# Turning the weights of an eight-headed attention in 32x32 blocks on VectorE, with two smaller changes in the layers before it

### Which function is being tuned?

```python
def layer2(x, adj):                      # additive scores
    lr = leaky(x @ U2[:, None] + x @ W2[None, :], 0.2)          # b, i, j, 64
    scores = where(adj > 0, einsum('bijc,c->bij', lr, yita), -1e12)
    agg = leaky(softmax(scores, 2) @ x, 0.2)
    return leaky((agg + (1 + beta) * x) @ linW.T + linb, 0.2)

def layer3(x, adj):                      # rank-one scores
    s = x @ W1 + b1
    logits = leaky((s @ a1)[:, None, :] + (s @ a2)[:, :, None], 0.01)
    return elu(softmax(where(adj > 0, logits, -9e15), axis=1) @ s)

def layer4(x, edges):                    # 8 heads of 64
    q, k, v = (x @ Wq + bq, x @ Wk + bk, x @ Wv + bv)           # b, m, h, d
    scores = einsum('bmhd,bnhd->bhmn', q, k) / 8 + edge_bias[edges]
    scores = where(edges > 0, leaky(scores, 0.2), -1e9)
    out = einsum('bhmn,bnhd->bmhd', softmax(scores, -1), v)
    return out.reshape(b, m, 512) @ Wp + bp
```

### What was edited?

In the fourth layer the weights are turned on VectorE in 32x32 blocks, SBUF to SBUF; the turns on TensorE and the copies out of PSUM go. Weighing is done once for a tile and all its eight heads, with 32 rows of contraction in each of four row tiles and two heads' halves of the sum in two column tiles; x comes a second time by DMA in an order that fits the blocks. The scores lie in three single banks and come in halves of 512 keys. All scores are negated, so that a minimum replaces the maximum and its negation; the sum over heads, the residual and the normalisation go to GpSimd. The mask is bf16. In the second layer a product with 128 equal columns of weights makes the key term on all partitions at once, and GpSimd adds it to the mask. In the third layer the fold writes into the accumulator's own banks.

```diff
@@ second layer
+                elif what == "key_rows":
+                    last = pe.matmul(psA[:, :], w["u"], B2[0:C, g % 2, i * HALF:(i + 1) * HALF], start=True, stop=True)
-            def add_key_term(k):
...
-                for h in range(n // HALF):
-                    pe.matmul(psS[k % 2][:, h * HALF:(h + 1) * HALF], w["ones"], T3[:, g % 2, h * HALF:(h + 1) * HALF],
-                              start=True, stop=False)
+                gp.tensor_tensor(mask[:, k % 2, :], mask[:, k % 2, :], TB[:, row, :], ALU.add).then_inc(mask_ready, 1)
@@ third layer
-                    last = pe.matmul(psA[:, t // 4, t % 4 * C:(t % 4 + 1) * C], ret[:, t * P:(t + 1) * P], fold,
+                    last = pe.matmul(psR[b % 2][:, t * C:(t + 1) * C], ret[:, t * P:(t + 1) * P], fold,
                                      start=True, stop=True)
@@ fourth layer, TensorE
+            def scores(k, half):
...
+                at = 4 * k + 2 * half
+                if at >= 2:
+                    pe.wait_ge(leaky_ready, at - 1)
+                for e in range(2):
+                    rows = slice(C * e, C * e + C)
+                    last = pe.matmul(psS[(at + e) % 3][:, :], Q[rows, t % 2, h, :],
+                                     xT[rows, b % 2, half * HALF:(half + 1) * HALF], start=True, stop=True)
-            def turn(k, e):
...
-                        last = pe.transpose(psT[:, side, j * P:(j + 1) * P], Z[:, k % 3, e, at:at + P], ident)
-            def weigh(k):
...
-                        last = pe.matmul(psO[C * e:C * e + C, h, :], X[:, at:at + C],
-                                         PT[:, k % 2, e, j * P:(j + 1) * P], start=j == 0, stop=j == tiles - 1)
+        STEPS = {0: (0, 4), 1: (4, 7), 3: (7, 10), 4: (10, 13), 5: (13, 16)}
+        def weigh_steps(i, gap):
+            m, c = divmod(2 * i + gap - 11, 2 * PAIRS)
+            return [(m, *STEPS[c])] if 0 <= m < T and c in STEPS else []
+            def weigh(m, first_step, end):
...
+                for step in range(first_step, end):
+                    for a in range(4):
+                        rows = slice(32 * a, 32 * a + 32)
+                        for e in range(2):
+                            at = 2 * step + e
+                            last = pe.matmul(psO[C * e:C * e + C, a, 0:32 * HEADS], Xr[rows, b % 2, at * C:(at + 1) * C],
+                                             ZT[rows, m % 3, at, :], start=step == 0, stop=step == blocks // 2 - 1)
-                    for h in range(PAIRS):
-                        last = pe.matmul(psA[:, h * P:(h + 1) * P], OT[:, m % 2, h, :], w["Wvp"][:, h, :],
+                    for h in range(HEADS):
+                        last = pe.matmul(psA[:, h * C:(h + 1) * C], OT[:, h, :], w["Wvp"][:, h, :],
                                          start=True, stop=True)
+            for i in range(U + 3 * PAIRS):
+                for gap in range(2):
+                    if i < U:
+                        scores(i, gap)
+                    for piece in weigh_steps(i, gap):
+                        weigh(*piece)
+                    for job in aux_jobs(i, gap):
+                        aux(job)
@@ fourth layer, ScalarE
-                act.activation(Z[:, k % 3, e, :], psS[:, e, :], ACT.Prelu, bias=bias[:, b % 2, head:head + 1],
-                               scale=w["scale"], alpha=GAT_SLOPE).then_inc(leaky_ready, 1)
+                act.activation(Z(k, e)[:, half * HALF:(half + 1) * HALF], psS[(4 * k + 2 * half + e) % 3][:, :], ACT.Prelu,
+                               bias=bias[:, b % 2, head:head + 1], scale=-HEAD_SLOPE * w["scale"],
+                               alpha=1.0 / HEAD_SLOPE).then_inc(leaky_ready, 1)
-                act.activation(PT[:, k % 2, e, 0:HALF], psT[:, 0, :], ACT.Copy).then_inc(copied_low, 1)
@@ fourth layer, VectorE
-                dve.tensor_copy(PT[:, k % 2, e, HALF:n], psT[:, 1, :]).then_inc(copied_high, 1)
+                dve.transpose(ZT[:, m % 3, :, at:at + 32], Z(k, e).rearrange("p (b i) -> p b i", i=32)).then_inc(turned, 1)
...
+                if 1 <= i <= U:
+                    turn(i - 1, 0)
...
+                if i < U:
+                    masked_min(i, 0)
+                    masked_min(i, 1)
+                if 1 <= i <= U:
+                    turn(i - 1, 1)
@@ fourth layer, GpSimd
+            def add_heads(m):
...
+                gp.tensor_tensor(part[:, 0:4 * C], prod[:, 0:4 * C], prod[:, 4 * C:8 * C], ALU.add).then_inc(halved, 1)
...
+                gp.tensor_tensor(y[:, m % 2, :], part[:, 7 * C:8 * C], X[:, m * C:(m + 1) * C], ALU.add).then_inc(y_ready, 1)
```

More of the change, by code:

```diff
@@ L120, in make_mask @@
                 gp.nop(nofuse=True)
-                gp.tensor_scalar(mask[:, k % 2, :], adj_in[:, k % 2, :], NEG, -NEG, ALU.mult,
-                                 ALU.add).then_inc(mask_ready, 1)
+                m, row = k - nb * tiles, k // tiles % 2
+                if m < 0:
+                    gp.tensor_scalar(mask[:, k % 2, :], adj_in[:, k % 2, :], NEG, -NEG, ALU.mult,
+                                     ALU.add).then_inc(mask_ready, 1)
+                    return
+                gp.tensor_scalar(mask[:, k % 2, :], adj_in[:, k % 2, :], NEG, -NEG, ALU.mult,
+                                 ALU.add).then_inc(mask_made, 1)
+                if m % tiles == 0:
+                    gp.wait_ge(aux_out, done("key_rows", k // tiles, 1))
+                gp.wait_ge(mask_made, m + 1)
+                gp.tensor_tensor(mask[:, k % 2, :], mask[:, k % 2, :], TB[:, row, :], ALU.add).then_inc(mask_ready, 1)
             def inverse_deviation(g):
@@ L213, in hidden_group @@
                                          hidden[:, (k * GROUPS + p) % SLOTS, q, h * HALF:(h + 1) * HALF],
-                                         start=p == 0 and layer == 0, stop=p == GROUPS - 1)
+                                         start=p == 0, stop=p == GROUPS - 1)
                 last.then_inc(hid_used, 1)
-            def add_key_term(k):
[L218 to L221, removed]
-                for h in range(n // HALF):
-                    pe.matmul(psS[k % 2][:, h * HALF:(h + 1) * HALF], w["ones"], T3[:, g % 2, h * HALF:(h + 1) * HALF],
-                              start=True, stop=False)
             for job in projection(0):
@@ L273, in aux @@
                     act.activation(A2[:, g % 2, :], psA[:, :], ACT.Copy).then_inc(aux_out, 1)
[L274 to L279, removed]
+                elif what == "key_rows":
+                    if g >= nb + 2:
+                        act.wait_ge(mask_ready, (g - 1) * tiles)
+                    act.activation(TB[:, g % 2, half], psA[:, :], ACT.Copy).then_inc(aux_out, 1)
                 else:
@@ L488, in _ @@
                 pe.matmul(psR[:, h:h + 1], wqT[:, h, 0:C], wkT[:, h, C:C + 1], start=True, stop=True)
-                pe.matmul(psW[side, pair * C:(pair + 1) * C], wvT[:, h, 0:C], wp[:, h, :], start=True, stop=True)
+                for g in range(2):
+                    pe.matmul(psW[C * g:C * g + C, h * C:(h + 1) * C], wvT[:, h, 0:C], wp[:, h, :], start=True, stop=True)
             pe.wait_ge(spread, 2)
@@ L505, in _ @@
             dve.tensor_copy(w["Rq"], psR[:, 0:HEADS])
[L506 to L511, removed]
+            dve.tensor_copy(w["Wvp"], psW[:, :].rearrange("p (h c) -> p h c", c=C))
+            dve.scalar_tensor_tensor(out=edge, in0=psE[:, 0:HEADS], scalar=w["scale"], in1=edge, op0=ALU.mult,
+                                     op1=ALU.add).then_inc(biased, 1)
+            dve.wait_ge(biased, 1)
+            dve.tensor_scalar(w["edge"], edge, -HEAD_SLOPE, None, ALU.mult)
+            dve.tensor_tensor(w["row"], psK[:, 0:C], bp, ALU.add)
 def heads_layer(nc, adj, out, w, X, buf, small, ident, nb, n):
     tiles = n // P
+    blocks = n // 32
     SLOTS_B = tiles * PAIRS
@@ L519, in heads_layer @@
     T = nb * tiles
[L520 to L524, removed]
+    Q, xT, bias, Xr, Zs = buf["Q"], buf["xT"], buf["bias"], buf["Xr"], buf["Z"]
+    adj_in, mask, ZT, OT, prod = buf["adj_in"], buf["mask"], buf["ZT"], buf["OT"], buf["prod"]
@@ L525, in heads_layer @@
+    part, y, yn, den, low, rden = buf["part"], buf["y"], buf["yn"], buf["den"], buf["low"], buf["rden"]
+    stats, mv, vare, rstd, halfc = buf["stats"], buf["mv"], buf["vare"], buf["rstd"], small[:, 8:9]
+    Z = lambda k, e: Zs[2 * (k % 3) + e]
     with ExitStack() as ctx:
         sem = lambda s: ctx.enter_context(nc.semaphore("m3" + s))
-        psS = ctx.enter_context(nc.psum_tensor("m3S", [P, 2, n], F32))
-        psT = ctx.enter_context(nc.psum_tensor("m3T", [P, 2, HALF], F32))
-        psO = ctx.enter_context(nc.psum_tensor("m3O", [P, PAIRS, P], F32))
+        psS = [ctx.enter_context(nc.psum_tensor(f"m3S{i}", [P, HALF], F32)) for i in range(3)]
+        psO = ctx.enter_context(nc.psum_tensor("m3O", [P, 4, HALF], F32))
@@ L530, in heads_layer @@
         psA = ctx.enter_context(nc.psum_tensor("m3A", [P, HALF], F32))
[L531 to L536, removed]
```

(174 more changed lines are left out.)

237 lines of the change are left out of this document (76 added, 161 removed).

### Where does the old version spend its time?

The page is one execution under the profiler, slowest core; times in us unless marked ns, Lnnn a source line. Parts: engine busy times, 40 slices in busy tenths (PEclk is TensorE's granted clock), DMA queues, the critical chain, the costliest instruction groups (busy, mean ns, idle before and its releaser), DMA issues. The chain is left out here.

```text
span 6057.8 us, 131997 instructions
## 1 busy us (share of the span) xinstructions
PE 5889.8 (97%) x53828; PEld 2701.6 (45%) x53828; DVE 5202.7 (86%) x8890; ACT 5284.7 (87%) x6081; POOL 649.8 (11%) x441
## 2 busy tenths in 40 slices
PE   8999999999999999999999999987799999999999
PEld 2333333333333333333333333334577766767766
DVE  8999999999999999999999999966577777777777
ACT  8999999999999998999989899967588888888887
POOL 0000000000000000000000000003212112112111
PEclk9999999999999999999999999988799999999999
DMA  1000000000000000000000000015100000000000
GB/s 40 19 19 19 19 19 19 19 19 19 19 19 19 19 15 19 19 19 15 19 19 19 15 19 19 15 48 150 48 23 24 20 24 24 20 24 24 20 24 10
DMA packets 109656, 147.66 MB, mean 24 GB/s; under 512 B 16966, under 2 KB 84294, under 8 KB 109062
## 3 DMA queue, kind: packets, MB, share of 16 engines
q1 hardware_dynamic: 108422, 139.15, 7.3%
q10 hardware_dynamic: 640, 0.07, 0.0%
HBM read 137.10 MB, written 2.10 MB: 23 GB/s over the span
## 5 line engine op out<-in xcount | busy, mean ns | idle before, releaser
L257 ACT ACTIVATE a_hidden<-a_B,a_A 128x1024 f32<-128x1024 f32 x3200 | 3435.4, 1139 | 288.1 <-PE apsS L211 284.4
L333 DVE TENSOR_SCALAR a_hidden<-a_B,a_A 128x1024 f32<-128x1024 f32 x4992 | 3481.7, 767 | 199.6 <-PE apsS L211 174.3
L211 PE MATMUL apsS<-a_hidden,a_w_sel 128*32 128x512 f32 x32768 | 3563.1, 594 | 2.8 <-DVE a_hidden L333 2.8
L211 PEld LDWEIGHTS apsS<-a_hidden,a_w_sel 128*32 128x32 f32 x32768 | 1045.4, 110 | 2407.4 <-issue 2023.3
L703 ACT ACTIVATE Z<-m3S,bias 128x1024 f32<-128x1024 f32 x512 | 569.7, 1113 | 307.2 <-PE m3S L646 307.2
L753 DVE CUSTOM_DVE_ANT_0 Z<-Z,mask 128x1024 f32<-128x1024 f32 x512 | 624.9, 1221 | 120.8 <-ACT Z L703 118.9
L766 DVE COPY PT<-m3T 128x512 f32<-128x512 f32 x512 | 354.1, 692 | 319.7 <-PE m3T L658 319.2
L658 PE MATMUL m3T<-ident,Z 128*128 128x128 f32 x4096 | 565.4, 279 | 42.9 <-DVE PT L766 41.1
L711 ACT ACTIVATE Z<-Z,negm 128x1024 f32<-128x1024 f32 x512 | 588.8, 1150 | 12.5 <-DVE negm L759 12.5
L658 PEld LDWEIGHTS m3T<-ident,Z 128*128 128x128 f32 x4096 | 440.9, 141 | 283.5 <-issue 275.8
L121 POOL TENSOR_SCALAR a_mask<-a_adj_in 128x1024 f32<-128x1024 int32 x128 | 181.1, 1415 | 3426.4 <-DVE small L342 2951.2
(11 more groups left out here) (163 smaller groups left out, 2681.7 us busy)
## 6 DMA issues: line engine op xcount, KB each, us to landing
a_adj_in<-adj SPq DMA_DIRECT2D x128, 512.0 KB, 3.3
adj_in<-adj SPq DMA_DIRECT2D x128, 512.0 KB, 3.9
out<-yn SPq DMA_DIRECT2D x64, 32.0 KB, 1.5
x_even<-x SPq DMA_DIRECT2D x1, 256.0 KB, 2.8
wqT<-L_wqT SPq DMA_DIRECT2D x1, 130.0 KB, 2.5
wkT<-L_wkT SPq DMA_DIRECT2D x1, 130.0 KB, 2.7
wvT<-L_wvT SPq DMA_DIRECT2D x1, 130.0 KB, 2.8
wp<-L_gnn_Wp SPq DMA_DIRECT2D x1, 128.0 KB, 2.8
```

The lines of the kernel that those rows point to most:

```text
L211: last = pe.matmul(psS[k % 2][32 * q:32 * q + 32, h * HALF:(h + 1) * HALF], w["sel"][layer][:, 30 - 2 * p:62 - 2 * p], hidden[:, (k * GROU ...
L257: act.activation(hidden[:, (k * GROUPS + p) % SLOTS, q, :], B2[:, g % 2, :], ACT.Relu, bias=A2[:, g % 2, pair:pair + 1]).then_inc(hid_act, 1)
L333: dve.tensor_scalar(hidden[:, (k * GROUPS + p) % SLOTS, q, :], B2[:, g % 2, :], A2[:, g % 2, pair:pair + 1], 0.0, ALU.add, ALU.max).then_i ...
```

### How long did it take before?

| what | value |
| --- | --- |
| time, median of 3 runs | 6055.87 us |
| the profiled execution: its time, its span | 6059.57 us, 6057.8 us |
| PE busy | 5889.8 us (97%) |
| DVE busy | 5202.7 us (86%) |
| ACT busy | 5284.7 us (87%) |
| POOL busy | 649.8 us (11%) |
| granted TensorE clock over the span | 0.986 |
| engines on the chain that ended last | PE 25%, DVE 2%, ACT 1% |
| its largest lines | L672 8%, L658 8%, L646 6% |

### What was predicted before the run?

TensorE was taken to bound the fourth layer before the change and VectorE after it, at 5.5 us a step with waits. The sum 6056 - 307 - 38 - 15 + 5 gave about 5700 us, range 5560 to 5900.

### Faster or slower?

Faster: a run takes 3.7% less time than it did.

The changed kernel takes 5830.36 us (median of 4, 5828.89 to 5834.82), the kernel before 6057.03 us; the ratio is 0.9625, with a 95% interval of 0.9608 to 0.9641. The profiled execution has a span of 5826.4 us, 231.4 less than the profiled one of before.

The account below looks back on a forecast made before the run.

Parts of the forecast that it names:

- one addition that was to hide: Second layer: GpSimd's extra addition was claimed to hide, adding no time.
- TensorE bounds the fourth layer, and the turns are what it loses: Fourth layer before: TensorE busy 1365.39 of 1400 us; the change takes away turns of 2.21 us a step.
- Weighing in eight array tiles stays near 2 us a step: Fourth layer, TensorE: twice the instructions, each twice as wide, stay near 2 us if the tiles run side by side.
- The strongest way to a slower kernel: Fourth-layer weighing: instructions still cost 61 ns, 3.9 us a step; steps of 7.1 us give 6105 us; slower had chance 0.09.
- VectorE becomes the bound, at 5.45 us a step: Fourth layer after: VectorE's 2.44 + 2.4 + about 0.6 us a step bounds it, 5.5 with waits on exponentials.
- VectorE's block turn: Fourth layer: one turn of 1024 elements a lane, estimated like the masked maximum of that length, 1.2 us.
- the prediction had 4.6: Fourth layer after: TensorE needs some 4.6 us a step, with projecting's doubled matmuls adding about 0.3.
- put at 4.8 us a step: Fourth layer after: ScalarE, losing its copies, comes to about 4.8 us a step.
- 256 steps at 1.2 us, less 5 for the tail, make 302 us: Fourth layer: 256 steps save 1.2 us each, 307 us; the longer tail costs 5.
- The second layer saves 38 us: Second layer: TensorE loses two matmuls a tile, 0.6 us, saving 38 us over 64 tiles.
- The third layer saves 15 us: Third layer: freed waits were put at 15 us saved.

### Why the prediction held in size, and which of its reasons did not

The time of 5830 us lies inside the predicted 5560 to 5900, 130 us above the 5700 given as likeliest. The forecast of a large gain was right, and so was its main reason. The step about the new bound was wrong, one cost was not seen, and one addition that was to hide did not hide entirely.

- **TensorE bounds the fourth layer, and the turns are what it loses.** Shown. This is the main cause of the measured gain: with as many transposes given back to TensorE in the changed kernel the time was 6208.48 us against 5830.36, above the 6054.11 of the kernel before. In the middle of a batch a step (two heads of one tile) went from 6.60 to 5.51 us, and with the turns back it was 7.08.
- **Weighing in eight array tiles stays near 2 us a step.** It measured 35.2 ns an instruction and 64 of them a step, 2.25 us, part of it at the lower clock; at full clock 48 take 1.55 us, 2.07 a step. The strongest way to a slower kernel, that each instruction still costs the 61 ns of before, did not come about. That the tiles run side by side fits what the Trainium skill says in "TensorEngine Tiling (Array Packing)", section Key Properties: different tiles can load weights and multiply at the same time. The trace agrees, with 35.2 ns an instruction where two tiles gave 61.5 on half the width.
- **VectorE becomes the bound, at 5.45 us a step.** This is the step that failed. Its number, 5.5 with waits, is near the 5.51 us that a step takes in the middle of a batch, but that is luck. VectorE's block turn was priced well (1.238 us for 1.2), yet when half of the block turns were left out VectorE fell from 94% to 76% busy and the time did not fall: it was 11.9 us more, 10.3 of them the memset that this run added. What the traces show in its place is TensorE's own list with one wait for ScalarE. In a tile at full clock TensorE works 19.27 of 21.24 us and stands once, for 1.98 us, behind ScalarE's copy of the results; in the tile beside it the clock is low right after this wait, and the tile takes 22.84 us. Per step that is 4.82 us of work, where the prediction had 4.6, 0.5 of waiting and, on the mean of the two tiles, 0.2 of low clock. Cutting that copy by 0.64 us a tile saved 51 us of the kernel's time; cutting the weighing from 16 steps to 10 saved 40. ScalarE is close behind. Its work, put at 4.8 us a step (0.5 more than its 5.52 of before less the 1.18 of its copies gives), measured 4.96, and with less weighing it had no idle time left in the gaps at full clock. How much of a tile belongs to either engine is not settled by these two cuts, as the clock moved with both of them; whether more banks of scores would help was not tried.
- **256 steps at 1.2 us, less 5 for the tail, make 302 us.** The fourth layer gave 182.5. Of the missing 120 us, seven batch changes cost 103: a batch takes 191.15 us and eight tiles from its middle 176.5. This is the term left out of the sum. (The kernel before paid 3.5 us a batch for the same work, inside its mean step of 6.70.) Three small jobs of the next batch, two turns of x and a row term, were placed right behind the queries, which VectorE copies late. So TensorE stood 3.6 us in front of each, and in the one followed in the trace ScalarE ran dry for 5.53 us and the granted clock was 0.50 afterwards. With these jobs moved half a step later, at equal work, the kernel took 5766.67 us: 63.7 us of the 103 were the place. The other 39 stay, between 5 and 6 us a batch: with TensorE as the bound the jobs were not free. How much of it is their own work and how much waits and clock was not separated. About 13 us more than the 5 allowed lie at the start and end of the layer, where the longer pipeline fills and drains: the layer less its steps and batch changes is 6 us before and 24 after. This is a remainder and was not followed in the trace.
- **The second layer saves 38 us.** It gave 34.1. TensorE lost its two matmuls, but VectorE's relu units rose from 767 to 819 ns each, while in the first layer, where GpSimd adds no key term, they stayed at 767. VectorE became busy 1798 of 1800 us, and TensorE, which had no idle time there, now stood for 8.7 of them. So GpSimd's addition seems not to hide entirely; whether it alone cost the 4 us was not tried.
- **The third layer saves 15 us.** The trace shows 15.0, with the weight preparation of the fourth layer in the same stretch. The figure was a guess, and which of the freed waits gave it was not looked into.

### What carries over to other kernels?

When a large piece of work leaves the engine that bounds a stage, look next at everything small in its list: a helper job that waits for another engine's copy holds up all that stands behind it, and on the critical engine even its own microseconds count. The busiest engine by share need not set the pace; leave out part of its work and see whether the time moves. Where several small jobs share one PSUM bank, put each of them where the copy of the one before has long been made. And look at the granted clock behind each regular wait, as a short wait can cost more than its length.

### What did the runs show of the hardware?

- A standstill of TensorE costs more than its length. In the changed kernel it stood for 3.6 us in front of the row term; the granted clock was 0.50, the 1.2 GHz level, for the next 5.3 us, and fifteen of the sixteen small matmuls took 3.37 us. With the three jobs moved half a step later, to where they wait for nobody, the weight loads of the same line have a median of 188 ns in place of 330. The shorter wait of 1.98 us behind ScalarE's copy was followed by the low clock in one tile (64 weighing instructions in 3.53 us) and not in the next (1.98 us). With the weighing cut from 16 steps to 10 the mean clock was 0.89 in place of 0.95, which took back part of what the shorter list gave.
- VectorE's minimum slows down while GpSimd makes the mask. Timeline of the changed kernel, GpSimd's instruction and the two minima around it:

```profile
4891.07 1.18 DVE L736 CUSTOM_DVE_ANT_0 Z<-Z,mask 128x1024 f32<-128x1024 f32 x1
4891.13 2.03 POOL L578 TENSOR_SCALAR mask<-adj_in 128x1024 bf16<-128x1024 int32 x1
...
4892.18 2.05 DVE L736 CUSTOM_DVE_ANT_0 Z<-Z,mask 128x1024 f32<-128x1024 f32 x1
```

The first minimum starts before GpSimd and takes its usual 1.18 us. GpSimd's instruction, 1.04 us in another tile, takes 2.03 and ends at 4893.16, and the minimum that starts at 4892.18 takes 2.05, as if each waited for the other's end in turn. The Trainium skill has the mechanism in "SBUF — State Buffer", section SBUF: two separate sides: the ports that VectorE and GpSimd share are held for a whole instruction and not split. By that rule the second minimum would end 1.18 us after 4893.16, at 4894.34; it ended at 4894.23.
